# TensorE's two loops over the time steps turn over at another place in the step

## The chip, the cores and the metric

The kernel runs on the 8 cores of one Trainium2 chip. Each core takes 8 of the 64 batch rows and runs the same program on them; the cores exchange nothing. The metric is the device time of one execution in microseconds, set by the slowest core. Before the change it is 488.26 us, the median of 3 runs (487.9 to 490.2).

## What is computed

Two recurrences run one after the other over T = 64 time steps, on 512 features. The first is a GRU cell, whose output is added to the input; its sum `x` then drives a second recurrence, a step of the Runge-Kutta method (RK4) for a pair of states q and p:

```python
gi = x_t @ W_ih + b_ih
gh = h @ W_hh + b_hh
r, z = sigmoid(i_r + h_r), sigmoid(i_z + h_z)
n = tanh(i_n + r * h_n)
h = (1 - z) * n + z * h
x_t = x_t + h

def derivative(q, p):
    dq = q - q**3 / 3 - p + x_t + tanh(q) @ coupling.T + bias
    dp = EPSILON * (q + ALPHA - BETA * p)
    return dq, dp
q, p = rk4_step(q, p)    # four derivatives, each at a point that needs the one before
out_t = x_t + clip(q)
```

The four derivatives of a step follow each other: each needs tanh of the q that the last one gave, times a 512x512 matrix. One step of the second recurrence has thus four stages in a row, and only the GRU's products, which belong to the next time step, are free to be placed between them.

## The kernel before

Features lie on the 128 partitions in KC = 4 chunks, a core's 8 batch rows on the columns. All weights are kept in SBUF as two float16 parts (high and low), and so are the operands; a product of a 128x128 weight tile is a matmul of 32 columns that holds the operand's high and low parts side by side. x @ W_ih is made ahead of the loop for the first half of the steps, and for the second half in 12 pieces (`late_input_row`, L238), one in every second step of the first loop.

TensorE's program is written by hand. A stage (`stage`, L268) is 16 matmuls with the coupling matrix's low part and 16 with its high part into the PSUM banks `cur`; they wait, in halves, for `th_done` (ScalarE's tanh, L409, into `mov`) and for `tl_done` (VectorE's low part of it, L669). After a stage, VectorE takes the sums from PSUM in two operations for each half (`add_low`, `next_q`, both at L589), and ScalarE takes the tanh of that for the next stage. The GRU's products for the next step stand between the stages: 32 matmuls each for `reset_sums` (after the first stage), `update_sums` (after the second) and `candidate_sums` (after the fourth). Between the third and the fourth stage stands nothing, or, in every second step of the first loop, the 12 matmuls of `late_input_row`. Stages alternate between two sets of `cur` and `mov`, by the parity of their number.

Steps 0 and 1 are written out. Steps 2 to 61 are two loops on TensorE alone, the first of 12 turns (MG) with the late input rows, the second of 18 without; a turn has two steps. Steps 62 and 63 are written out again. VectorE, ScalarE and GpSimd run programs that are unrolled over all 64 steps. Since their semaphores count on, TensorE takes the counts of a turn off at its end (`forget`, L337: three decrements, by TensorE's sequencer), so that the waits inside the loop can be for the same small numbers in every turn:

```python
with pe.Fori(0, MG) as m:
    step(0, 1)
    step(4, 2, m)
    forget(2, 8)
```

A turn of the loop thus ends behind `candidate_sums` of its second step: the three decrements at L339 to L341, an addition to the loop's register, a compare-and-branch (both recorded at the loop's line, L344 or L348), in the first loop also a register move; then the first stage of the next step. "Turn-over" below is this stretch of the sequencer. "Fourth stage" is the stage `n + 3` of `step` (L316), before which TensorE waits for the tanh.

Of the kernel before, what the change touches and what calls it, by code (L numbers as in the profile page):

```python
# [48 lines left out]

def gru_fhn(nc, x, cond, w_ih, w_hh, vecs_in, coupling, out):  # L50
    _, NX, KC, CX = x.shape
    B = cond.shape[2]
    HALF_T = CX // B
# [49 lines left out]
    with ctx:  # L103
        def sb(name, shape, dt=F32):
            return ctx.enter_context(nc.sbuf_tensor(name, shape, dt))

        def bank(name):
            return ctx.enter_context(nc.psum_tensor(name, [P, BANK], F32))
# [4 lines left out]
        def sems(*names):  # L113
            return [sem(n) for n in names]
# [28 lines left out]
        mov = [sb("mov0", [P, KC, SLOT], F16), sb("mov1", [P, KC, SLOT], F16)]  # L143
# [9 lines left out]
        cur = [[bank(f"cur{a}{b}") for b in range(2)] for a in range(2)]  # L153
# [14 lines left out]
        rhn_done, npre_done, n_done, hmn_done, zd_done, h_done, hhi_done, hlo_done = sems(  # L168
            "rhn_done", "npre_done", "n_done", "hmn_done", "zd_done", "h_done", "hhi_done", "hlo_done")
# [50 lines left out]
        @block.tensor  # L220
        def _(pe):
            def input_row(out_cols, half, w_hi, w_lo, start):

                for k in range(KC):
                    hi, lo = xhi[:, half, k, :], xlo[:, half, k, :]
                    for e, (wp, xp) in enumerate(((w_hi(k), hi), (w_hi(k), lo), (w_lo(k), hi))):
                        last = nc.tensor.matmul(out_cols, wp, xp, start=start and k == e == 0, stop=False, skip_group_check=True)  # L227
                last.then_inc(gi_sum, 1)

            def input_item(n):  # L230

                for j in range(2):
                    row = ITEM_ROWS[n] + j
                    m = GATE_OF_ROW[row // KC] * KC + row % KC
                    input_row(item_banks[n][:, j * CX:(j + 1) * CX], 0, lambda k: wih[0][:, k, m * P:(m + 1) * P],
                              lambda k: wih[1][:, k, m * P:(m + 1) * P], j == 0)

            def late_input_row(m):  # L238

                pe.wait_ge(x1lo_done, KC)  # L240
                input_row(x_b[0][:, 0:CX], 1, lambda k: wih[0][:, k, bass.ds(m * P, P)],
                          lambda k: wih[1][:, k, bass.ds(m * P, P)], True)

            def gru_sums(bank, at, gate, first, tiles, done=None):

                for i, k in tiles:
                    m = gate * KC + i
                    slot = bank[:, (at + i) * SLOT:(at + i + 1) * SLOT]
                    nc.tensor.matmul(slot[:, WITH_LOW_WEIGHTS], whh[1][:, k, m * P:(m + 1) * P], hmov[:, k, WITH_LOW_WEIGHTS],  # L249
                                     start=first and i == k == 0, stop=False, skip_group_check=True)  # L250
                    last = nc.tensor.matmul(slot[:, WITH_HIGH_WEIGHTS], whh[0][:, k, m * P:(m + 1) * P],  # L251
                                            hmov[:, k, WITH_HIGH_WEIGHTS], start=False, stop=False, skip_group_check=True)
                if done is not None:
                    last.then_inc(done, 1)

            TILES = [(i, k) for i in range(KC) for k in range(KC)]

            def candidate_sums(h_count):
                pe.wait_ge(hlo_done, h_count)
                gru_sums(rn_b, KC, 2, True, TILES)  # L260

            def reset_sums():
                gru_sums(rn_b, 0, 0, False, TILES, rn_sum)

            def update_sums():
                gru_sums(z_b, 0, 1, True, TILES, z_sum)

            def stage(n):  # L268

                banks, t = cur[n % 2], mov[n % 2]  # L270

                def product(wp, m, mh, k, cols, start=False):
                    i = m - HALVES[mh][0]
                    slot = banks[mh][:, i * SLOT:(i + 1) * SLOT]
                    return nc.tensor.matmul(slot[:, cols], wp[:, k, m * P:(m + 1) * P], t[:, k, cols],  # L275
                                            start=start, stop=False, skip_group_check=True)


                for kh, (k0, k1) in enumerate(HALVES):
                    pe.wait_ge(th_done, 2 * n + kh + 1)  # L280
                    for mh, (m0, m1) in enumerate(HALVES):
                        for m in range(m0, m1):
                            for k in range(k0, k1):
                                product(cpl[1], m, mh, k, WITH_LOW_WEIGHTS, start=m == m0 and k == 0)

                for mh, (m0, m1) in enumerate(HALVES):
                    for kh, (k0, k1) in enumerate(HALVES):
                        if mh == 0:
                            pe.wait_ge(tl_done, 2 * n + kh + 1)
                        for m in range(m0, m1):  # L290
                            for k in range(k0, k1):
                                last = product(cpl[0], m, mh, k, WITH_HIGH_WEIGHTS)
                    last.then_inc(cur_sum, 1)


            pe.wait_ge(x0lo_done, 1)
            pe.wait_ge(hlo_done, 1)
            HALF_ITEMS = 2 * ITEMS // 3
            for n in range(HALF_ITEMS):
                pe.wait_ge(wih_lo_done, (1 + n // (ITEMS // 3)) * KC)  # L300
                input_item(n)
            pe.wait_ge(whh_lo_done, KC)
            gru_sums(rn_b, 0, 0, True, TILES)
            for k in range(KC):
                pe.wait_ge(whh_lo_done, KC + k + 1)
                gru_sums(rn_b, KC, 2, False, [(i, k) for i in range(KC)], rn_sum if k == KC - 1 else None)
            pe.wait_ge(wih_lo_done, 3 * KC)
            for n in range(HALF_ITEMS, ITEMS):
                input_item(n)
            for k in range(KC):  # L310
                pe.wait_ge(whh_lo_done, 2 * KC + k + 1)
                gru_sums(z_b, 0, 1, k == 0, [(i, k) for i in range(KC)], z_sum if k == KC - 1 else None)
            pe.wait_ge(cpl_lo_done, KC)
            pe.wait_ge(gi_done, ITEMS)

            def step(n, h_count, input_row_of=None):  # L316

                stage(n)
                reset_sums()
                stage(n + 1)  # L320
                update_sums()
                stage(n + 2)
                if input_row_of is not None:
                    late_input_row(input_row_of)
                stage(n + 3)
                candidate_sums(h_count)

            stage(0)
            candidate_sums(2)
            reset_sums()  # L330
            stage(1)
            update_sums()
            stage(2)
            stage(3)
            candidate_sums(3)
            step(4, 4)
            def forget(h_count, stages):  # L337

                pe.sem_inc(hlo_done, -h_count)  # L339
                pe.sem_inc(th_done, -2 * stages)  # L340
                pe.sem_inc(tl_done, -2 * stages)  # L341

            forget(4, 8)
            with pe.Fori(0, MG) as m:  # L344
                step(0, 1)
                step(4, 2, m)
                forget(2, 8)
            with pe.Fori(0, (LOOP_TO - GI_LOOP_TO) // UNROLL):  # L348
                step(0, 1)
                step(4, 2)  # L350
                forget(2, 8)
            stage(0)
            reset_sums()
            stage(1)
            update_sums()
            stage(2)
            stage(3)
            for n in range(4, 8):
                stage(n)

        @block.scalar
        def _(act):
# [514 lines left out]
```

## Time and profile before

| what | us |
|---|---|
| median of 3 runs | 488.26 (487.9 to 490.2) |
| the profiled execution | 488.29 |
| its longest span of a core, core 0 (first to last instruction) | 486.5 |
| spans of the 8 cores | 483.7 to 486.5 |

The profiled execution is 1.8 us longer than the span of its slowest core, and it lies at the median of the runs. The profile's views are of core 0. A line of a timeline gives the start, the length and the number of instructions that are merged in it, and in square brackets how long the engine had been idle and what ended that; a matmul's length, 0.18 us for one, is mostly its way through the array, and a new one starts every 0.025 us at the full clock. PE is TensorE, PEld its weight loads, PEldq its sequencer, DVE VectorE, ACT ScalarE, POOL GpSimd.

### The profile page before, as it was taken

How to read it: one execution, taken by the hardware profiler on the slowest of the kernel's cores; microseconds unless marked ns; L12 is line 12 of the kernel's file. 1: busy time of each engine (PE TensorE's matmuls, PEld its weight loads, DVE VectorE, ACT ScalarE, POOL GpSimd, SP SyncE). 2: the span in 40 equal slices, each digit the busy share in tenths (PEclk: the TensorE clock that was granted, in tenths of full speed). 3: DMA queues.
4: the chain of work that ended last, by engine and by line, in shares of the span. 5: the costliest groups of instructions: out<-in, count | busy, mean ns of one | idle time of the engine just before them, and what ended most of it. 6: DMA issues, size and time to landing. Idle time of an engine off the chain costs nothing.

```text
span 486.5 us, 37245 instructions; the slowest of 8 cores (483.7 to 486.5 us)
## 1 busy us (share of the span) xinstructions
PE 418.4 (86%) x14624; PEld 403.1 (83%) x14624; DVE 430.5 (88%) x3429; ACT 294.8 (61%) x2039; POOL 221.7 (46%) x914
## 2 busy tenths in 40 slices
PE   0886969999999999999898988889888998888995
PEld 0666868889899988899888988889888898888884
DVE  2666977999999999999999999999999999999996
ACT  3765545666666666666656666666666666666663
POOL 0002763454445444544555545455444554445543
PEclk9988988999999999999999999998899888889997
DMA  6970000000000000000000000000000000000000
GB/s 144 333 218 3 5 3 2 1 12 1 1 1 1 12 1 1 1 13 1 5 3 1 12 1 1 1 13 1 1 2 0 12 1 1 1 12 1 1 1 14
DMA packets 5835, 10.21 MB, mean 21 GB/s; under 512 B 896, under 2 KB 1920, under 8 KB 5760
## 3 DMA queue, kind: packets, MB, share of 16 engines
q1 hardware_dynamic: 5760, 9.47, 6.8%
q14 instruction: 60, 0.49, 0.4%
q8 instruction: 15, 0.25, 0.2%
HBM read 8.42 MB, written 1.05 MB: 19 GB/s over the span
## 4 chain that ended last, share of the span: by engine, by line
PE 82%; DVE 8%; issue 4%; ACT 4%; DMA 2%; POOL 1%; SPq 0%; POOLq 0%; DVEq 0%
PE cur L275 43%; PE rn_b L251 10%; PE rn_b L249 10%; PE z_b L249 5%; PE z_b L251 5%; PE x_b L227 5%; ACT mov L409 3%; PE cur L227 3%; DVE part L589 2%; DVE q L589 2%; DMA xr<-in_x 2%; DVE wih_lo L589 1%; DVE lin L589 1%; DVE mov L669 0%; ACT gi L378 0%
## 5 line engine op out<-in xcount | busy, mean ns | idle before, releaser
L275 PE MATMUL cur<-mov,cpl_lo 128*128 128x32 f16 x4096 | 144.1, 178 | 44.2 <-ACT mov L409 40.8
L275 PEld LDWEIGHTS cur<-mov,cpl_lo 128*128 128x128 f16 x4096 | 122.9, 96 | 53.1 <-ACT mov L409 49.5
L275 PE MATMUL cur<-mov,cpl_hi 128*128 128x32 f16 x4096 | 146.6, 178 | 0.8 <-DVE mov L669 0.7
L275 PEld LDWEIGHTS cur<-mov,cpl_hi 128*128 128x128 f16 x4096 | 125.4, 96 | 1.4 <-DVE mov L669 1.2
L409 ACT ACTIVATE mov<-q 128x16 f16<-128x16 f32 x384 | 79.7, 207 | 65.5 <-DVE q L589 65.5
L249 PE MATMUL rn_b<-hmov,whh_lo 128*128 128x32 f16 x2048 | 119.0, 177 | 0.0
L251 PE MATMUL rn_b<-hmov,whh_hi 128*128 128x32 f16 x2048 | 119.0, 177 | 0.0
L249 PEld LDWEIGHTS rn_b<-hmov,whh_lo 128*128 128x128 f16 x2048 | 108.9, 97 | 0.0
L251 PEld LDWEIGHTS rn_b<-hmov,whh_hi 128*128 128x128 f16 x2048 | 108.8, 96 | 0.0
L589 DVE SCALAR_TENSOR_TENSOR part<-cur,base 128x16 f32<-128x16 f32 x512 | 86.2, 174 | 23.9 <-PE cur L275 22.9
L669 DVE TENSOR_TENSOR mov<-t,mov 128x16 f16<-128x16 f32 x512 | 90.4, 177 | 5.9
L493 POOL TENSOR_TENSOR zs<-zs,zterm 128x32 f32<-128x32 f32 x192 | 48.3, 252 | 77.7 <-ACT zterm L367 77.7
L410 ACT ACTIVATE t<-q 128x16 f32<-128x16 f32 x384 | 76.6, 200 | 0.0
L249 PE MATMUL z_b<-hmov,whh_lo 128*128 128x32 f16 x1024 | 59.8, 178 | 0.0
L251 PE MATMUL z_b<-hmov,whh_hi 128*128 128x32 f16 x1024 | 59.8, 178 | 0.0
L589 DVE SCALAR_TENSOR_TENSOR q<-cur,part 128x16 f32<-128x16 f32 x384 | 58.3, 167 | 0.0
L409 ACT ACTIVATE mov<-qraw 128x16 f16<-128x16 f32 x128 | 26.6, 208 | 51.6 <-DVE qraw L589 51.6
L249 PEld LDWEIGHTS z_b<-hmov,whh_lo 128*128 128x128 f16 x1024 | 54.7, 97 | 0.0
L251 PEld LDWEIGHTS z_b<-hmov,whh_hi 128*128 128x128 f16 x1024 | 54.6, 96 | 0.0
L493 POOL TENSOR_TENSOR lin<-lin,lin_term 128x32 f32<-128x32 f32 x192 | 48.0, 250 | 9.7 <-DVE hn L589 0.4
L589 DVE SCALAR_TENSOR_TENSOR v<-sq,q 128x32 f32<-128x32 f32 x256 | 51.2, 200 | 0.0
L683 DVE TENSOR_TENSOR sq<-q 128x32 f32<-128x32 f32 x256 | 51.0, 199 | 0.0
(78 smaller groups left out, 802.3 us busy)
## 6 DMA issues: line engine op xcount, KB each, us to landing
wih_raw<-in_w_ih SPq DMA_DIRECT2D x12, 256.0 KB, 8.8
whh_raw<-in_w_hh SPq DMA_DIRECT2D x12, 256.0 KB, 8.6
xr<-in_x SPq DMA_DIRECT2D x2, 512.0 KB, 11.0
cpl_raw<-in_coupling SPq DMA_DIRECT2D x4, 256.0 KB, 13.4
out<-y SPq DMA_DIRECT2D x8, 128.0 KB, 2.1
vecs<-in_vecs SPq DMA_DIRECT2D x1, 14.0 KB, 2.2
h<-in_cond SPq DMA_DIRECT2D x1, 16.0 KB, 7.7
```

The costliest lines, as they stand in the source:

```text
L227: last = nc.tensor.matmul(out_cols, wp, xp, start=start and k == e == 0, stop=False, skip_group_check=True)
L249: nc.tensor.matmul(slot[:, WITH_LOW_WEIGHTS], whh[1][:, k, m * P:(m + 1) * P], hmov[:, k, WITH_LOW_WEIGHTS], start=first and i == k == 0, ...
L251: last = nc.tensor.matmul(slot[:, WITH_HIGH_WEIGHTS], whh[0][:, k, m * P:(m + 1) * P], hmov[:, k, WITH_HIGH_WEIGHTS], start=False, stop=Fa ...
L275: return nc.tensor.matmul(slot[:, cols], wp[:, k, m * P:(m + 1) * P], t[:, k, cols], start=start, stop=False, skip_group_check=True)
L409: nc.scalar.activation(mov[n % 2][:, k0:k1, HI], src[:, k0:k1, :], ACT.Tanh).then_inc(th_done, 1)
L410: nc.scalar.activation(t32[:, k0:k1, :], src[:, k0:k1, :], ACT.Tanh).then_inc(t32_done, 1)
L493: return nc.gpsimd.tensor_tensor(flat(o), flat(a), flat(b), op)
L589: return nc.vector.scalar_tensor_tensor(out=o, in0=a, scalar=k, in1=b, op0=op0, op1=op1)
L669: nc.vector.tensor_tensor(mov[n % 2][:, k0:k1, LO], t32[:, k0:k1, :], mov[n % 2][:, k0:k1, HI], ALU.subtract).then_inc(tl_done, 1)
L683: nc.vector.tensor_tensor(flat(sq), flat(q[s]), flat(q[s]), ALU.mult).then_inc(sq_done, 1)
```

## The change

Nothing is computed differently, and no instruction is added to a step. The loops' bodies are cut at another place: a turn now begins with the fourth stage of one step, runs a whole step, and ends with the third stage of the step after it (`two_steps` and `to_third`). Three stages of step 2 move in front of the first loop, and three stages of step 62 move from behind the second loop into it. Since a turn now begins with an odd stage, `stage` gets a second argument, which swaps the two sets of `cur` and `mov`. `forget` is called at the end of a turn as before, and once more, with two decrements, in front of the first loop.

```diff
-            def stage(n):
-
-                banks, t = cur[n % 2], mov[n % 2]
+            def stage(n, turned=0):
+
+                banks, t = cur[(n + turned) % 2], mov[(n + turned) % 2]
...
-            def step(n, h_count, input_row_of=None):
-
-                stage(n)
-                reset_sums()
-                stage(n + 1)
-                update_sums()
-                stage(n + 2)
-                if input_row_of is not None:
-                    late_input_row(input_row_of)
-                stage(n + 3)
-                candidate_sums(h_count)
...
-            step(4, 4)
+            stage(4)
+            reset_sums()
+            stage(5)
+            update_sums()
+            stage(6)
+            stage(7)
+            candidate_sums(4)
             def forget(h_count, stages):
 
-                pe.sem_inc(hlo_done, -h_count)
+                if h_count:
+                    pe.sem_inc(hlo_done, -h_count)
                 pe.sem_inc(th_done, -2 * stages)
                 pe.sem_inc(tl_done, -2 * stages)
 
+            def to_third(n, turned):
+                stage(n, turned)
+                reset_sums()
+                stage(n + 1, turned)
+                update_sums()
+                stage(n + 2, turned)
+
+            def two_steps(input_row_of=None):
+                stage(0, 1)
+                candidate_sums(1)
+                to_third(1, 1)
+                if input_row_of is not None:
+                    late_input_row(input_row_of)
+                stage(4, 1)
+                candidate_sums(2)
+                to_third(5, 1)
+                forget(2, 8)
+
             forget(4, 8)
+            to_third(0, 0)
+            forget(0, 3)
             with pe.Fori(0, MG) as m:
-                step(0, 1)
-                step(4, 2, m)
-                forget(2, 8)
+                two_steps(m)
             with pe.Fori(0, (LOOP_TO - GI_LOOP_TO) // UNROLL):
-                step(0, 1)
-                step(4, 2)
-                forget(2, 8)
-            stage(0)
-            reset_sums()
-            stage(1)
-            update_sums()
-            stage(2)
-            stage(3)
-            for n in range(4, 8):
-                stage(n)
+                two_steps()
+            for n in range(5):
+                stage(n, 1)
```

On TensorE before the change, the end of the second loop's body and what follows it (the branch leads back to a row that reads like the one below it: the first stage of a step; the decrements are not listed):

```order
L249 MATMUL rn_b<-hmov,whh_lo 128x32
L251 MATMUL rn_b<-hmov,whh_hi 128x32
L348 REGISTER_ALU
L348 COMPARE_AND_BRANCH
L275 MATMUL cur00<-mov0,cpl_lo 128x32 [waits th_done]
L275 MATMUL cur00<-mov0,cpl_lo 128x32 x3
L275 MATMUL cur01<-mov0,cpl_lo 128x32 x4
```

The turn-over stands between the last of `candidate_sums` (rn_b) and a step's first stage, which uses the even banks.

The same place of the program after the change (the end of the second loop's body, whose line is now L364):

```order
L275 MATMUL cur00<-mov0,cpl_hi 128x32 [waits tl_done]
L275 MATMUL cur00<-mov0,cpl_hi 128x32 x3
L275 MATMUL cur01<-mov0,cpl_hi 128x32 x8
L364 REGISTER_ALU
L364 COMPARE_AND_BRANCH
L275 MATMUL cur10<-mov1,cpl_lo 128x32 [waits th_done]
L275 MATMUL cur10<-mov1,cpl_lo 128x32 x3
```

The turn-over now stands between a step's third stage (even banks) and its fourth (odd banks), with no other matmul between them.

And after the change, inside that body, the boundary between two steps at which the turn-over stood:

```order
L249 MATMUL rn_b<-hmov,whh_lo 128x32
L251 MATMUL rn_b<-hmov,whh_hi 128x32
L275 MATMUL cur00<-mov0,cpl_lo 128x32 [waits th_done]
L275 MATMUL cur00<-mov0,cpl_lo 128x32 x3
L275 MATMUL cur01<-mov0,cpl_lo 128x32 x4
```

`candidate_sums` and the next step's first stage now follow each other directly at every boundary, as they did before only in the middle of a turn. On the four other engines no instruction moves.

## Rows read from the trace of the kernel before

**Rows 1.** The page: its head, and section 4, the chain of waits by engine
```profile
span 486.5 us, 37245 instructions; the slowest of 8 cores (483.7 to 486.5 us)
...
PE 82%; DVE 8%; issue 4%; ACT 4%; DMA 2%; POOL 1%; SPq 0%; POOLq 0%; DVEq 0%
```
**Rows 2.** Waits of TensorE (engine, line, waited for: total us, times, longest)
```profile
PE cur L275 <- ACT mov L409: 40.8, 83, 0.6
```
**Rows 3.** Timeline of TensorE, third stage to the next step's first, inside a turn
```profile
286.56 0.55 PE L275 MATMUL cur<-mov,cpl_hi 128*128 128x32 f16 x16
287.71 0.58 PE L275 MATMUL cur<-mov,cpl_lo 128*128 128x32 f16 x16 [0.60 <-ACT mov L409]
...
289.37 0.18 PE L251 MATMUL rn_b<-hmov,whh_hi 128*128 128x32 f16 x1
289.39 0.28 PE L275 MATMUL cur<-mov,cpl_lo 128*128 128x32 f16 x5
```
**Rows 4.** Timeline of ScalarE: the tanh for the stages at 287.71 and at 289.39
```profile
287.44 0.21 ACT L409 ACTIVATE mov<-q 128x16 f16<-128x16 f32 x1 [0.21 <-DVE q L589]
...
289.07 0.21 ACT L409 ACTIVATE mov<-qraw 128x16 f16<-128x16 f32 x1 [0.86 <-DVE qraw L589]
```
**Rows 5.** Timeline of TensorE, a turn-over of the second loop
```profile
282.52 0.18 PE L251 MATMUL rn_b<-hmov,whh_hi 128*128 128x32 f16 x1
282.94 0.22 PE L275 MATMUL cur<-mov,cpl_lo 128*128 128x32 f16 x2 [0.24 <-ACT mov L409]
```
**Rows 6.** Timeline of TensorE, a turn-over of the first loop
```profile
145.77 0.18 PE L251 MATMUL rn_b<-hmov,whh_hi 128*128 128x32 f16 x1
146.28 0.28 PE L275 MATMUL cur<-mov,cpl_lo 128*128 128x32 f16 x5 [0.33 <-ACT mov L409]
```
**Rows 7.** Sequencer at L339, 282 to 283 us (ns min/median/max, first to last start)
```profile
L339 PEldq EVENT_SEMAPHORE  x1: 51/51/51, 282.1 to 282.1; - x1
```
**Rows 8.** Sequencer at L339, the first loop's turn-over, 145 to 146.5 us
```profile
L339 PEldq EVENT_SEMAPHORE  x1: 51/51/51, 145.4 to 145.4; - x1
```
**Rows 9.** A third stage's end, then the late row's first sequencer operation (156 to 157)
```profile
156.36 0.55 PE L275 MATMUL cur<-mov,cpl_hi 128*128 128x32 f16 x16
...
L227 PEldq FUSED_REGOPS  x3: 46/46/46, 156.5 to 157.0; - x3
```
**Rows 10.** Timeline: the fourth stages of steps 13, 14, 15, 33 and 62
```profile
144.19 0.56 PE L275 MATMUL cur<-mov,cpl_lo 128*128 128x32 f16 x16
151.04 0.58 PE L275 MATMUL cur<-mov,cpl_lo 128*128 128x32 f16 x16 [0.60 <-ACT mov L409]
158.06 0.20 PE L275 MATMUL cur<-mov,cpl_lo 128*128 128x32 f16 x2
280.86 0.58 PE L275 MATMUL cur<-mov,cpl_lo 128*128 128x32 f16 x16 [0.60 <-ACT mov L409]
475.86 0.58 PE L275 MATMUL cur<-mov,cpl_lo 128*128 128x32 f16 x16 [0.60 <-ACT mov L409]
```
**Rows 11.** Stretches: us, each engine's busy time, TensorE's granted clock, DMA
```profile
81.62:234.20 152.58, 142.47 (x5060) 139.02 (x5061) 140.01 (x1168) 96.67 (x695) 73.82 (x308) 1.00 0.01 4
234.20:475.86 241.66, 215.62 (x8065) 210.18 (x8065) 229.66 (x1910) 149.65 (x1118) 120.99 (x504) 0.94 0.01 4
336.40:339.80 3.40, 3.40 (x131) 3.40 (x131) 2.89 (x24) 1.99 (x16) 2.08 (x9) 0.51 0.01 2
287.71:294.18 6.47, 5.87 (x224) 5.77 (x225) 6.33 (x55) 4.15 (x33) 3.35 (x14) 1.00 0.00 1
334.23:341.29 7.06, 6.22 (x225) 6.02 (x225) 6.47 (x55) 4.14 (x33) 3.39 (x14) 0.76 0.00 1
```
**Rows 12.** DMA: the page's instruction queues, then that of 250 to 470 us
```profile
q14 instruction: 60, 0.49, 0.4%
q8 instruction: 15, 0.25, 0.2%
...
q14 instruction: 30, 0.25, 0.4%
```

## Prediction

> **What bounds the kernel now.** I read the page's chain first, then who waits for whom, then the timeline of TensorE around a turn-over, the sequencer's own records there, and last the stretches with the granted clock. The chain says that TensorE's work makes up 82% of the 486.5 us span [rows 1]: the reader is to see that most of a step is matmuls issued one behind the other, so any pause of TensorE that is not needed by the data is paid in full. The waits [rows 2] give 40.8 us of TensorE idle "until the tanh", 83 times. That one line hides two kinds, and the timeline parts them.
>
> The first kind is real. A step's fourth stage needs the tanh of the third stage's result and nothing stands between the two: the last matmul of the third stage starts at 286.56 + 0.55 - 0.18 = 286.93, the fourth stage at 287.71 [rows 3]. That is 0.78 us from start to start, 0.60 of it shown as idle. The tanh ended at 287.44 + 0.21 = 287.65 [rows 4], 0.06 before, so this wait belongs to the data: sums, two VectorE operations, tanh.
>
> The second kind is the turn-over of the loop. Inside a turn the next step follows without a pause: last matmul of the candidate sums at 289.37, first stage at 289.39 [rows 3], with its tanh over at 289.28 [rows 4]. At the end of a turn the same boundary takes 282.52 to 282.94 = 0.42 us in the second loop [rows 5] and 145.77 to 146.28 = 0.51 in the first [rows 6]. The profile writes these 0.24 and 0.33 us of idle to the tanh as well, but it is the sequencer: it begins the three decrements, the addition and the branch at 282.1 [rows 7] and is through with them when the next matmul comes at 282.94, some 0.85 us later; 145.4 to 146.28 in the first loop, 0.9 us [rows 8]. The part ahead of the last matmul is covered by matmuls already queued; the rest is the pause. The net price is 0.42 - 0.02 = 0.40 us and 0.51 - 0.02 = 0.49 us.
>
> **What the change does to it.** *Removed:* the turn-over between the candidate sums and the next first stage. What is late next there? In the middle of a turn that boundary runs at 0.02 us with the tanh 0.11 us ready [rows 3, 4], so nothing waits behind it; the price comes back whole.
>
> *Added:* the same sequencer work between third and fourth stage, where TensorE waits 0.78 us from start to start anyway. Whether it fits depends on how early the sequencer gets to it. The trace shows that place once: in the first loop the late row's first register operation stands right behind the third stage, and it starts at 156.5, while that stage's last matmul starts at 156.36 + 0.55 - 0.18 = 156.73 [rows 9]. So the sequencer runs about 0.23 us ahead there. The turn-over would end at -0.23 + 0.85 = 0.62 us after the last matmul's start in the second loop and at 0.67 in the first, against 0.78: hidden, with 0.16 and 0.11 us to spare. Bounds: with no lead at all it would end at 0.85 and 0.9 and make the fourth stage late by 0.07 and 0.12 us, together 18 x 0.07 + 12 x 0.12 = 2.7 us; the other end is 0. I take 0, as the lead is read at the very place. Behind the waiting first weight load of the fourth stage stands only that stage, as before, and the decrements at the new place take counts that TensorE has already waited for. No DMA queue and no other engine's program is moved; SyncE, GpSimd, ScalarE and VectorE keep their order.
>
> *The edges.* The entry into the first loop and one more pair of decrements also lie at such a wait: nothing. Steps 62 and 63 keep their work.
>
> **The sum**, against the profiled execution. In the second loop a step inside a turn takes 6.47 us, 287.71 to 294.18 [rows 11]; a step with a turn-over takes 280.86 to 287.71 = 6.85 [rows 3, 10]. Both end in the same wait of 0.60 for the tanh, and neither hands a debt to the next step. The fourth stages of steps 26 and 62 lie 241.66 us apart [rows 10, 11]; 36 steps at 6.47 make 232.9. That is **8.8 us** less. In the first loop the step with the late row takes 151.04 to 158.06 = 7.02 and the one with the turn-over 144.19 to 151.04 = 6.85 [rows 10], without it 6.85 - 0.49 = 6.36. From step 4 to step 26 there are 11 of each, now 152.58 us [rows 11], then 11 x 13.38 = 147.2: **5.4 us** less. The turn-over into step 4 lies ahead of that stretch: **0.5 us**. Together 14.7 us; the profiled execution took 488.29 us, which is the median of the runs within 0.03, so **473.6 us** for both.
>
> Of the 8.8 us, some 1.7 are not the pause itself. In the second loop the granted clock averages 0.94 [rows 11]: 12% of 241.66 us, or 29 us, at the lower level (1.2 instead of 2.4 GHz), in pieces of 3.4 us such as 336.40 to 339.80, so eight or nine of them. A step with such a piece takes 7.06 instead of 6.85 [rows 10, 11], 8 x 0.21 = 1.7 us. What TensorE did before the fall: in that step the wait at 334.23 and the turn-over follow each other at about 2 us, as they do in every turn of the second loop. In the first loop they are 146.28 to 151.04, nearly 5 us, apart [rows 6, 10], and the clock stays at 1.00 for 152 us [rows 11]. After the change there is one pause of 0.60 in 6.47 us, and steps with that pause alone show 1.00 [rows 11]. So I expect the clock to stay up between steps 4 and 62.
>
> **A rule against it.** The loop's code is not fetched anew at a turn: queue q8 moves 15 packets of instructions in the whole run and none from 250 to 470 us, where 16 turns lie; only q14 moves there, 30 packets [rows 12], and the three engines with unrolled programs need new code all the time. The Trainium skill (Runtime: NRT & Kernel Launch, section "Instruction fetch mechanics") says that a taken branch to a target outside the current two pages of instructions stalls until a DMA has brought the target page. By that rule each turn-over would contain a fetch, a stretch that the wait of 0.78 us might not cover. The rows here show none.
>
> **Rivals.**
>
> *The cover is too short* (0.08). The sequencer has no lead behind the third stage, since the last waits for VectorE's low part stand 12 matmuls ahead of its end. For it: those waits hold the sequencer, which they don't at the old place. Against: the 0.23 us above. Time: 473.6 + 2.7 = 476.3.
>
> *The clock keeps falling* (0.08): the wait alone suffices once the steps are shorter. Against: the undisturbed steps and the first loop. Time: 473.6 + 1.7 = 475.3.
>
> *No change* (0.04): the short step lives on slack that the turn-over gives VectorE, which is busy 6.33 of 6.47 us [rows 11]; when every step is short it falls behind, and the wait for the tanh grows by what was removed. Against: the wait is the same 0.60 after a short and after a long step, so VectorE had caught up both times. Time: 488.
>
> *Slower* (0.04): at its new place the branch leads to code that is no longer held, and a packet has to come. Priced from the page: 0.2% of 16 engines' 486.5 us over 15 packets is 1.04 us each [rows 1, 12]. The turn-over then ends 0.62 + 1.04 = 1.66 us after the last matmul, 0.88 too late, 30 times: 26.4 us. Time: 473.6 + 26.4 = 500.0. It decides from the point where a turn-over ends 0.78 + 14.7 / 30 = 1.27 us after the third stage's last matmul. Against: the body has the same length as before, and q8 was silent.
>
> *The change doesn't do what it says:* excluded; in the order of the program the branch stands between the two stages.
>
> **How the numbers follow.** The forecast has 0.76. Its own spread: the lead is read to 0.05 us, the prologue and the edges vary by about a microsecond between cores (spans 483.7 to 486.5 [rows 1]), so 472 to 475. The range adds the first two rivals, whose times lie at 475.3 and 476.3: 471.6 to 476.8, and leaves out the last two (0.08) and the tails. A measurement here tells 0.5%, or 2.4 us, from no change. Faster by more than that: 0.76 + 0.08 + 0.08 = 0.92; same 0.04; slower 0.04.
>
> **What would show it.** Right: every boundary behind the candidate sums at 0.02 us, fourth-stage waits still 0.60, the branch's records lying inside them, steps of 6.47 throughout the second loop, pairs of 13.4 in the first, clock 1.00 from step 4 to step 62, TensorE's waits for the tanh fewer by 30. Wrong: fourth-stage waits over 0.65 with the tanh long over (cover too short), waits over 0.65 that end with a late tanh (VectorE), packets on q8 during the second loop, or stretches at the lower clock in it.

## The result, and the profile after

| | us |
|---|---|
| before, median of 4 runs beside it | 488.26 (487.9 to 490.2) |
| after, median of 4 runs | 474.44 (473.93 to 474.86) |
| ratio after / before | 0.9709, 95% interval 0.9681 to 0.9736 |
| the profiled execution after | 473.93 |
| its longest span of a core, core 1 | 472.1 |

The change takes 13.8 us off, 2.9%. The forecast was 473.6, in a range of 471.6 to 476.8.

The page of the changed kernel: its head, the busy time of each engine, and the chain of waits by engine.

```profile
span 472.1 us, 37247 instructions; the slowest of 8 cores (468.6 to 472.1 us)
...
PE 412.0 (87%) x14624; PEld 400.2 (85%) x14624; DVE 429.8 (91%) x3429; ACT 296.7 (63%) x2039; POOL 221.6 (47%) x914
...
PE 73%; DVE 16%; ACT 4%; issue 3%; DMA 2%; SPq 1%; POOL 1%; POOLq 0%; DVEq 0%
```

The span is 14.4 us shorter than in [rows 1]. The share of TensorE in the chain falls from 82% to 73% and that of VectorE rises from 8% to 16%. VectorE did not become slower: 6.35 us in a step (below), 6.33 before [rows 11]. As I read it, with TensorE's own pauses gone what ends last in a step is more often the data, and the chain goes over VectorE's sums to the tanh.

The waits of TensorE that end with the tanh (engine, line, waited for: total us, times, longest):

```profile
PE cur L275 <- ACT mov L417: 33.2, 55, 0.6
```

Before, that line had 83 waits and 40.8 us [rows 2]. Listed one by one in TensorE's timeline, the 83 were 55 of about 0.6 us and 28 of 0.20 to 0.42 us, and those 28 lie where a loop turns over. After, the 55 are there as they were, and no shorter one.

Now the place to which the turn-over was moved. TensorE's timeline around a turn of the second loop (start, length, work, idle time before it):

```profile
278.64 0.55 PE L275 MATMUL cur<-mov,cpl_hi 128*128 128x32 f16 x16
279.80 0.58 PE L275 MATMUL cur<-mov,cpl_lo 128*128 128x32 f16 x16 [0.60 <-ACT mov L417]
280.22 0.61 PE L275 MATMUL cur<-mov,cpl_hi 128*128 128x32 f16 x16
...
281.46 0.18 PE L251 MATMUL rn_b<-hmov,whh_hi 128*128 128x32 f16 x1
281.48 0.28 PE L275 MATMUL cur<-mov,cpl_lo 128*128 128x32 f16 x5
```

The sequencer's records of that turn-over, the first and the last of its three decrements and the branch (ns of one, start in us):

```profile
L335 PEldq EVENT_SEMAPHORE  x1: 51/51/51, 278.8 to 278.8; - x1
L337 PEldq EVENT_SEMAPHORE  x1: 51/51/51, 279.1 to 279.1; - x1
L364 PEldq COMPARE_BRANCH  x1: 207/207/207, 279.3 to 279.3; - x1
```

And the tanh for which the fourth stage waits:

```profile
279.52 0.22 ACT L417 ACTIVATE mov<-q 128x16 f16<-128x16 f32 x1 [0.21 <-DVE q L597]
```

The third stage's last matmul starts at 278.64 + 0.55 - 0.18 = 279.01. The sequencer begins at 278.8, some 0.2 us ahead of it, and ends its branch at 279.3 + 0.2 = 279.5. The tanh ends at 279.74, and the fourth stage comes at 279.80, 0.79 us after that last matmul, idle for the same 0.60 as in [rows 3]. So the turn-over lies wholly inside a wait that the data set. The boundary that it left, 281.46 to 281.48, takes 0.02 us.

Stretches (us, each engine's busy time, TensorE's granted clock, DMA): fourth stage of step 4 to that of step 26, of step 26 to that of step 62, and one step of the second loop.

```profile
80.14:227.94 147.80, 141.17 (x5060) 138.53 (x5061) 139.78 (x1168) 97.28 (x695) 73.80 (x308) 1.00 0.01 4
227.94:461.35 233.41, 211.67 (x8064) 208.06 (x8065) 228.67 (x1910) 150.78 (x1118) 120.77 (x504) 1.00 0.01 4
279.80:286.28 6.48, 5.88 (x225) 5.78 (x225) 6.35 (x55) 4.19 (x33) 3.35 (x14) 1.00 0.00 1
```

Against [rows 11]: 152.58 to 147.80 is 4.8 us, 241.66 to 233.41 is 8.25 us, and the clock of the second loop is 1.00 instead of 0.94. The way to step 4 is 1.5 us shorter, 0.5 of it the turn-over that lay there; I put the other microsecond down to nothing in the change, as the prologue is the same program and another core is shown: over the eight cores the way to step 4 takes 79.1 to 81.6 us before and 77.2 to 80.1 after. The end behind step 62 takes 0.07 longer. Together 4.8 + 8.25 + 1.5 - 0.07 = 14.4 us, the difference of the spans.

In the first loop, the fourth stages of steps 13 and 14 show what a step costs that had a turn-over:

```profile
140.92 0.56 PE L275 MATMUL cur<-mov,cpl_lo 128*128 128x32 f16 x16
...
147.33 0.58 PE L275 MATMUL cur<-mov,cpl_lo 128*128 128x32 f16 x16 [0.60 <-ACT mov L417]
```

6.41 us, where [rows 10] give 6.85. The fourth stage of step 15, behind a late row, follows at 154.36, so 7.03 us later.

The instruction queues of DMA from 250 to 455 us:

```profile
q14 instruction: 28, 0.23, 0.4%
```

As before [rows 12], q8 is silent while the loop turns.

### The profile page after: what moved, and what is told of

Read it like the earlier page. It is cut to its first block, busy times and chain, and to the rows that moved or that the text cites. A ratio compares the mean times of both kernels' runs of the same rounds, so it can differ in the third digit from the quotient of the medians.

```text
span 472.1 us, 37247 instructions; the slowest of 8 cores (468.6 to 472.1 us)
## 1 busy us (share of the span) xinstructions
PE 412.0 (87%) x14624; PEld 400.2 (85%) x14624; DVE 429.8 (91%) x3429; ACT 296.7 (63%) x2039; POOL 221.6 (47%) x914
## 3 DMA queue, kind: packets, MB, share of 16 engines
HBM read 8.42 MB, written 1.05 MB: 20 GB/s over the span
## 4 chain that ended last, share of the span: by engine, by line
PE 73%; DVE 16%; ACT 4%; issue 3%; DMA 2%; SPq 1%; POOL 1%; POOLq 0%; DVEq 0%
PE cur L275 39%; PE rn_b L249 10%; PE rn_b L251 10%; PE x_b L227 5%; DVE part L597 4%; DVE q L597 3%; PE z_b L251 3%; PE z_b L249 3%; ACT mov L417 3%; PE cur L227 2%; DMA wih_raw<-in_w_ih 2%; DVE mov L677 2%; DVE lin L597 2%; DVE z L597 1%; DVE base L597 1%
## 5 line engine op out<-in xcount | busy, mean ns | idle before, releaser
L418 ACT ACTIVATE t<-q 128x16 f32<-128x16 f32 x384 | 77.2, 201 | 0.0
```

The costliest lines, as they stand in the source:

```text
L418: nc.scalar.activation(t32[:, k0:k1, :], src[:, k0:k1, :], ACT.Tanh).then_inc(t32_done, 1)
```

## The experiments

The theory: at its old place each turn-over of some 0.85 us of sequencer work is paid with what its lead (how far the sequencer runs ahead of TensorE) doesn't cover, and at its new place a wait of 0.78 us covers it with 0.11 to 0.16 us to spare; the clock of the second loop comes back because two pauses 2 us apart become one. The rivals: the gain comes from somewhere else (the other order of the program, the clock alone, one of the loops); the cover is not what hides the turn-over; the loop's code has to be fetched at a turn. "Before" and "after" in the diffs say which kernel was edited.

### More sequencer work at the old place

Three additions to a semaphore that nobody waits for are put into `forget` of the kernel before.

```diff
+        spare = sem("spare")
...
                 pe.sem_inc(tl_done, -2 * stages)
+                for _ in range(3):
+                    pe.sem_inc(spare, 1)
```

> The kernel before with three more semaphore additions in every turn-over (30 turns, and one more time ahead of the loops). The decrements there stand about 0.155 us apart, so a turn-over gets 0.46 us longer. If the turn-over at the old place is paid in full, as the theory says: 30 x 0.46 = 14 us more, 502 us, the pause behind the candidate sums 0.88 us in the second loop. If the old place had hidden part of it, or if the pause came from the tanh and not from the sequencer: under 495 us.

502.29 us (500.94 to 502.54), ratio 1.0272 (1.0255 to 1.0289), 13.65 us over the kernel before on that chip (488.64). TensorE's timeline at a turn of the second loop:

```profile
290.01 0.18 PE L252 MATMUL rn_b<-hmov,whh_hi 128*128 128x32 f16 x1
290.89 0.56 PE L276 MATMUL cur<-mov,cpl_lo 128*128 128x32 f16 x16 [0.70 <-ACT mov L412]
```

The pause grows from 0.42 [rows 5] to 0.88 us, so one addition costs 0.153 us, close to the 0.155 expected, and 13.65 / 30 turns = 0.455 us a turn is what three cost. At the old place what is added to the sequencer's work is paid in full. The releaser is still given as the tanh, though the last tanh for that stage was over at 289.94 + 0.20 = 290.14, 0.75 us before the restart:

```profile
289.94 0.20 ACT L412 ACTIVATE mov<-qraw 128x16 f16<-128x16 f32 x1
```

### The same work at the new place: one addition, then three

The same edit in the changed kernel, with 1 and with 3 additions.

> The changed kernel with one more semaphore addition in every turn-over, 0.155 us. Theory (the turn-over ends 0.6 us after the third stage's last matmul, the wait lasts 0.78): still hidden in the second loop, at most 0.05 us late in the first, so 474.4 to 475.2 us. Rival (the cover is just used up, or only partly there): 30 x 0.155 = 4.7 us more, 479 us.

> The changed kernel with three more semaphore additions in every turn-over, 0.46 us. Theory: the first 0.19 us (second loop) and 0.12 us (first loop) are hidden, the rest is paid: 18 x 0.27 + 12 x 0.34 = 9 us, 483.5 us, with the fourth stage's pause 1.05 us from start to start; if that longer single pause also brings the lower clock back, up to 3 us more. Rival (no limit to the cover, the wait grows with nothing): 474.4 us. Rival (nothing is covered): 474.4 + 14 = 488 us.

One addition: 474.41 us (473.5 to 474.56), ratio 0.9705 (0.9689 to 0.9721), no difference from the changed kernel. Three: 485.14 us (484.65 to 485.47), ratio 0.9927 (0.9911 to 0.9944), 10.7 us over the changed kernel. The turn's fourth stage in TensorE's timeline with one addition:

```profile
292.48 0.55 PE L276 MATMUL cur<-mov,cpl_hi 128*128 128x32 f16 x16
293.63 0.53 PE L276 MATMUL cur<-mov,cpl_lo 128*128 128x32 f16 x14 [0.60 <-ACT mov L420]
```

With three, first a fourth stage in the middle of a turn, then one at a turn:

```profile
278.82 0.55 PE L276 MATMUL cur<-mov,cpl_hi 128*128 128x32 f16 x16
279.98 0.58 PE L276 MATMUL cur<-mov,cpl_lo 128*128 128x32 f16 x16 [0.60 <-ACT mov L420]
...
285.30 0.55 PE L276 MATMUL cur<-mov,cpl_hi 128*128 128x32 f16 x16
286.74 0.57 PE L276 MATMUL cur<-mov,cpl_lo 128*128 128x32 f16 x16 [0.88 <-ACT mov L420]
```

With one, 292.48 + 0.55 - 0.18 to 293.63 is still 0.78 us; in the first loop, where the margin was smaller, it is 0.81 to 0.84, and 0.90 in the first turn. That longer pause does not show in the time: from the fourth stage of step 4 to that of step 26 the core shown takes 147.61 us, where the changed kernel took 147.80.

With three it is 1.07 instead of 0.79 in the turn shown, and 1.05 on average over this core's turns, so some 0.27 of the added 3 x 0.155 = 0.465 us show and some 0.19 are hidden, where the prediction had worked out 0.16 to spare. In the first loop the pause is 1.11 to 1.21, on average 0.36 longer. As pauses that makes 18 x 0.27 + 12 x 0.36 = 9.2 us of the 10.7. The first loop pays less than its pauses: on core 6, whose clock stays up there, the stretch from step 4 to step 26 takes 150.52 us, 2.8 us or 0.26 a turn more than the same core of the changed kernel (147.70); what gives the rest back is open.

```profile
81.25:231.77 150.52, 140.24 (x5060) 137.91 (x5061) 139.61 (x1167) 96.47 (x694) 73.55 (x309) 1.00 0.01 4
```

What is left of the 10.7 goes with the clock, which now falls. On the slowest core, the one that sets the time, it is

```profile
85.00:470.00 385.00, 348.97 (x12882) 343.11 (x12879) 364.38 (x3017) 241.56 (x1777) 191.64 (x796) 0.89 0.01 4
```

and on the others 0.90 to 0.94.

So the wait hides the turn-over, and the margin is one addition wide. A gain from the new order as such would not depend on the turn-over's length.

### A turn-over in the middle of the matmuls

If the turn-over doesn't lie at a wait at all but far from one, the theory says that its price stays and the clock comes back. The loops are cut in the middle of `reset_sums`, 16 of its 32 matmuls on each side.

```diff
+            def reset_first():
+                gru_sums(rn_b, 0, 0, False, TILES[:HALF])
+
+            def reset_rest():
+                gru_sums(rn_b, 0, 0, False, TILES[HALF:], rn_sum)
+
+            def rest_of_step(n, h_count, input_row_of=None):
+                reset_rest()
+                stage(n + 1, 1)
...
+            def two_steps(input_row_of=None):
+                rest_of_step(-1, 1)
...
+                candidate_sums(2)
+                stage(7, 1)
+                reset_first()
+                forget(2, 8)
```

> The loops turn over in the middle of the reset sums, behind the first stage: a third place, where TensorE does not wait for data, and which lies more than 2 us from the wait before the fourth stage on either side. Theory: the pause is paid as at the old place, 18 x 0.40 + 12 x 0.49 = 13 us over the changed kernel, but without the stretches of the lower clock in the second loop, which cost 1.7 us before: 486 to 487 us, granted clock 1.00 from step 4 to step 62. If the lower clock does not depend on the turn-over lying close behind the wait: 488.3 us with eight or so such stretches. If the gain of the change came from the loops' other shape (what is peeled off ahead of and behind them) and not from the place: 474 us.

488.19 us (487.52 to 490.98), ratio 1.0001 (0.9984 to 1.0018): as slow as before. Its waits and the granted clock over the loops:

```profile
PE cur L275 <- ACT mov L438: 33.2, 55, 0.6
PE rn_b L249 <- issue: 8.2, 29, 0.4
```

```profile
85.00:470.00 385.00, 349.18 (x12770) 339.84 (x12767) 362.99 (x2995) 240.93 (x1761) 191.44 (x791) 1.00 0.01 4
```

The line with the tanh is now the same as in the changed kernel, and the pauses of the turn-over have a line of their own, "issue". That confirms the reading of [rows 2]: two kinds in one line. The clock stays at 1.00, as expected, on all eight cores from step 4 to step 62. But the time is 1 to 2 us above what was expected; it is the 488.3 that the rival gave, though without the stretches of the lower clock that the rival put it down to. The timeline of some turns shows where a part of it lies:

```profile
283.64 0.18 PE L251 MATMUL rn_b<-hmov,whh_hi 128*128 128x32 f16 x1
284.09 0.19 PE L249 MATMUL rn_b<-hmov,whh_lo 128*128 128x32 f16 x1 [0.27 <-issue]
...
284.20 0.18 PE L249 MATMUL rn_b<-hmov,whh_lo 128*128 128x32 f16 x1
284.36 0.19 PE L251 MATMUL rn_b<-hmov,whh_hi 128*128 128x32 f16 x1
```

Behind the pause of 0.45 us follows a second one five matmuls later, 284.20 to 284.36. It is there in 6 to 9 of the 18 turns of the second loop, by core, so it makes about a microsecond (6 to 9 times 0.16 - 0.025 us, an estimate). The kernel before shows no such second pause behind its turn-overs. What makes it is open. It makes no idle time that the profile writes down, since a matmul's length covers it.

### One loop alone

Only the second loop is cut at the new place; the first one has the body of the kernel before (`step`, as it was).

```diff
             forget(4, 8)
+            with pe.Fori(0, MG) as m:
+                step(0, 1)
+                step(4, 2, m)
+                forget(2, 8)
             to_third(0, 0)
             forget(0, 3)
-            with pe.Fori(0, MG) as m:
-                two_steps(m)
```

> Only the second loop turns over before the fourth stage; the first keeps the old place. Theory: the second loop's share of the gain is 18 x 0.40 = 7 us of pauses and about 1.7 us of the lower clock, 8.7 together, so 479.5 to 480 us; the first loop's 12 pauses of 0.49 (5.4 to 5.9 us) stay. If the gain came mostly from the edges (entry into the loops, the peeled stages): under 477 or over 485 us.

479.91 us (479.05 to 482.56), ratio 0.9838 (0.9795 to 0.988), which leaves some 2 us either way. The stretches of the two loops, fourth stage of step 4 to that of step 26 and from there to that of step 62, tell it more sharply:

```profile
80.96:233.34 152.38, 142.48 (x5061) 139.03 (x5061) 139.81 (x1168) 96.48 (x695) 73.72 (x308) 1.00 0.01 4
233.34:466.63 233.29, 211.78 (x8064) 207.93 (x8065) 228.15 (x1910) 149.56 (x1118) 120.54 (x504) 1.00 0.01 4
```

The first loop takes what it took before (152.58), the second what it takes in the changed kernel (233.41). The waits for the tanh are 66, 11 more than in the changed kernel.

By the times, the second loop gives 488.04 - 479.91 = 8.1 us, where the prediction had 8.8, and what is left for the first is 479.91 - 474.44 = 5.5, where it had 5.4 + 0.5.

### Bodies that are too long to be held

The rival that gave a slower kernel had the loop's code fetched at a turn. To see its price, the second loop gets bodies of 6 steps, in the kernel before and in the changed one, and then of 4 steps in the changed one.

```diff
-            with pe.Fori(0, (LOOP_TO - GI_LOOP_TO) // UNROLL):
-                step(0, 1)
-                step(4, 2)
-                forget(2, 8)
+            with pe.Fori(0, (LOOP_TO - GI_LOOP_TO) // 6):
+                for s in range(6):
+                    step(4 * s, s + 1)
+                forget(6, 24)
```

> The kernel before with six steps instead of two in a turn of the second loop: 6 turn-overs there instead of 18, at the old place. Theory (the price is that of the turn-over, at whatever distance): 12 x 0.40 = 4.8 us of pauses less and two thirds of the lower clock's 1.7 us, so 482 to 483.5 us, if the longer body needs no fetching. Rival (a body three times as long has to be fetched anew at each turn): packets of instructions on the queue that was silent during the second loop, and 483 us plus whatever those fetches stall TensorE.

```diff
-            with pe.Fori(0, (LOOP_TO - GI_LOOP_TO) // UNROLL):
-                two_steps()
+            with pe.Fori(0, (LOOP_TO - GI_LOOP_TO) // 6):
+                for s in range(6):
+                    stage(4 * s, 1)
+                    candidate_sums(s + 1)
+                    to_third(4 * s + 1, 1)
+                forget(6, 24)
```

> The changed kernel with six steps instead of two in a turn of the second loop. Theory (the turn-over is fully hidden, so fewer of them give nothing): 474.4 us within 0.5 if the body needs no fetching. Rival (each hidden turn-over still costs something that does not show as a wait): up to 12 x 0.1 = 1 us less. Rival (the longer body is fetched anew): slower, with packets on the instruction queue that was silent during the second loop; how much slower says what the change would have cost had its branch led to code that is not held.

The third has 4 in place of 6, and `forget(4, 16)`.

> The changed kernel with four steps instead of two in a turn of the second loop, 9 turns. With six steps the body was fetched anew at each turn: the branch alone took 3.9 to 4.5 us and a second pause of 2.7 us followed, some 7 us for each turn that goes back, five of them. If a body of four steps is still held: 474.4 us within 0.6, the branch 0.21 us, no packets on that instruction queue between the loop's first pass and its last. If it is not: 8 turns x 7 us = 56 us more, up to 530 us; something between means that only a part of the body is fetched.

| | us | ratio to the kernel before |
|---|---|---|
| before, 6 steps a turn | 516.62 (515.15 to 517.66) | 1.0571 (1.0529 to 1.0612) |
| after, 6 steps a turn | 512.35 (511.86 to 515.52) | 1.0502 (1.0452 to 1.0551) |
| after, 4 steps a turn | 525.18 (524.35 to 530.12) | 1.0785 (1.0727 to 1.0843) |

All three are slower, with fewer turn-overs. In the kernel before with 6 steps a turn, the branch of the second loop (ns min/median/max) and queue q8 over the whole run:

```profile
L348 PEldq COMPARE_BRANCH  x6: 79/3749/4684, 268.4 to 498.0; - x6
```

```profile
q8 instruction: 84, 1.38, 1.2%
```

A branch now takes 3.7 us in place of 0.21, and q8 moves 84 packets where it moved 15 [rows 12]. In TensorE's timeline there are two stops, at the branch and 54 matmuls behind it:

```profile
318.56 0.61 PE L275 MATMUL cur<-mov,cpl_lo 128*128 128x32 f16 x16 [4.72 <-issue]
...
321.87 0.21 PE L249 MATMUL rn_b<-hmov,whh_lo 128*128 128x32 f16 x1 [1.69 <-issue]
```

In the changed kernel with 6 steps, its branch, and a turn in TensorE's timeline:

```profile
L364 PEldq COMPARE_BRANCH  x6: 79/4016/4462, 266.6 to 499.2; - x6
```

```profile
312.97 0.55 PE L275 MATMUL cur<-mov,cpl_hi 128*128 128x32 f16 x16
317.83 0.61 PE L275 MATMUL cur<-mov,cpl_lo 128*128 128x32 f16 x16 [4.31 <-issue]
318.28 0.29 PE L275 MATMUL cur<-mov,cpl_hi 128*128 128x32 f16 x5
321.12 0.47 PE L275 MATMUL cur<-mov,cpl_hi 128*128 128x32 f16 x11 [2.55 <-issue]
...
324.85 0.44 PE L275 MATMUL cur<-mov,cpl_hi 128*128 128x32 f16 x11 [0.18 <-issue]
```

The pause at the branch is 317.83 - 313.34 = 4.49 us, 3.7 more than the wait for the tanh; 21 matmuls on there is a second of 2.6 us, and later one of 0.18: 6.5 us a turn that goes back. Five such turns make 32 of the 37.9 us between this kernel and the changed one; the clock is 0.93 here, and I have not taken the other 5 apart. With 4 steps a turn, the same, with queue q8 from 250 to 455 us:

```profile
L364 PEldq COMPARE_BRANCH  x9: 76/3642/3879, 254.5 to 512.5; - x9
...
q8 instruction: 57, 0.93, 1.8%
```

```profile
257.88 0.61 PE L275 MATMUL cur<-mov,cpl_lo 128*128 128x32 f16 x16 [3.59 <-issue]
258.33 0.29 PE L275 MATMUL cur<-mov,cpl_hi 128*128 128x32 f16 x5
261.24 0.48 PE L275 MATMUL cur<-mov,cpl_hi 128*128 128x32 f16 x11 [2.62 <-issue]
```

The same two pauses, in 8 turns, 50.7 us over the changed kernel or 6.3 a turn. At the old place with 6 steps it is (516.62 - 483) / 5 = 6.7 us, against the 483 us expected without a fetch; at the new place 37.9 / 5 = 7.6 and 6.3. The price is of one size at both places, so it belongs to the body's length. A body of 2 steps, some 2 x 225 matmuls and as many weight loads, turns without a packet; one of twice that does not.

The Trainium skill (Runtime: NRT & Kernel Launch, section "Instruction fetch mechanics") has a taken branch wait for a DMA of its target's page when that lies outside the current two pages. For bodies of 4 and 6 steps the runs agree: branches of 3.6 to 4.0 us (medians) and packets on q8. For the body of 2 steps they don't: 900 instructions are more than two pages of the 256 that the same section gives a page, yet q8 was silent; the measurement decides. The section also gives TensorE room for 2048 instructions; a body of 4 steps, some 1800, was not held.

## Why the prediction was right, and where a size was off

**Two kinds of wait in one line.** Right, and shown twice: 55 of 83 waits stay and 28 go, and with the turn-over in `reset_sums` the profile parts them itself. I had said 30 fewer. The line held only 28 of the 30 turn-overs: in the timeline of before, 11 in the first loop and 17 in the second. The one into step 4 stands under "issue" there (0.3 us), and the one that leaves the second loop, whose branch isn't taken, under nothing.

**The lead and the cover.** Right in its mechanism and its size. The lead read at the late row, 0.23 us, is that of the turn-over at its new place, and the margin worked out from it, 0.16 and 0.11 us, is what the runs with one and three additions show: one of 0.155 leaves the second loop's pause as it was and lengthens the first loop's by 0.03 to 0.06 us in all but one turn (by the margin 0 and 0.045), three lengthen them by 0.27 and 0.36 (by the margin 0.305 and 0.355).

**The clock.** Right for this kernel: 1.00, the level of 2.4 GHz, from step 4 to step 62 on all eight cores. The reason that I gave, two pauses about 2 us apart, is at most half borne out. For it: with the turn-over in `reset_sums`, farther from the wait, the same pauses bring no fall. Against its being the whole: with one pause of 1.05 us on average in every second step and 0.78 in the others the clock is 0.89 to 0.94, by core. And the first experiment, the kernel before with three additions, has these two stretches on the core shown, step 4 to step 26 and step 26 to step 62:

```profile
81.95:240.32 158.36, 143.08 (x5060) 139.59 (x5061) 140.41 (x1168) 97.09 (x695) 74.08 (x308) 0.98 0.01 4
240.32:489.83 249.51, 215.18 (x8064) 209.75 (x8065) 229.81 (x1910) 150.42 (x1118) 121.49 (x504) 0.96 0.01 3
```

In its second loop, where pauses of 0.78 and 0.88 us follow each other, the clock falls less than with 0.78 and 0.42 (0.94 [rows 11]); in its first loop it falls too, where it stayed at 1.00 before and the pauses lie nearly 5 us apart. And in the runs with one addition and with the second loop alone, one core of eight shows one fall of 3.4 us in the second loop, with no pause but the changed kernel's. What decides is open.

**The first loop's term.** Forecast 5.4 us, measured 4.8. The mis-sized step is the turn-over's net price of 0.49: the step became 6.41 and not 6.36. The first stage behind the boundary, in the changed kernel:

```profile
149.01 0.55 PE L275 MATMUL cur<-mov,cpl_lo 128*128 128x32 f16 x16
149.42 0.58 PE L275 MATMUL cur<-mov,cpl_hi 128*128 128x32 f16 x16
```

The second half of the same stage in the kernel before, and the last of VectorE's low parts of the tanh in the changed kernel:

```profile
146.68 0.56 PE L275 MATMUL cur<-mov,cpl_hi 128*128 128x32 f16 x16
...
149.31 0.16 DVE L677 TENSOR_TENSOR mov<-t,mov 128x16 f16<-128x16 f32 x1
```

From first to last matmul it takes 149.01 to 149.42 + 0.58 - 0.18 = 149.82, 0.81 us. In the kernel before, behind the pause, it took 0.78: it started at 146.28 [rows 6], and its second half at 146.68, 0.56 us long, so that the last matmul started at 147.06. I read this as the low parts of the tanh being ready by then: without the pause the last of them ends at 149.31 + 0.16 = 149.47, when that second half has already begun. So the pause gave back 0.03 of itself, where the prediction had it give back nothing; the other 0.02 is within what the timeline's hundredths tell. The step with the late row took 7.03 instead of 7.02.

**The second loop's term.** Forecast 8.8, measured 8.25: 36 steps of 6.48 instead of 6.47 on the core shown, 0.5 us together (233.0 to 233.6 us for the 36 steps over the eight cores, where the sum had 232.9). The prologue's microsecond, which was not forecast, makes up for most of both misses, so that the profiled execution came out 0.3 us from the sum; that closeness is luck. The median of the runs lies 0.8 us over the forecast.

**The slower rival.** Rightly held unlikely, but wrongly priced: I gave a fetch 1.04 us, one packet, and a kernel of 500 us. A turn-over that fetches costs over 6 us, as the bodies of 4 and 6 steps show; 28 of them (30 turn-overs, less the two that leave a loop) would have made 474.4 + 28 x 6.3 = 651 us, an estimate from the run with 4 steps. The price of one packet is not the price of a stop: the sequencer halts twice, and with 4 steps a turn of some 32 us moves about nine packets (an estimate from the 57 in 205 us). **No change**, by VectorE, is out: the wait stays 0.60 with VectorE busy for 6.35 of 6.48 us.

What was left untried is filling the remaining 0.60 us before the fourth stage with the GRU's matmuls: their order and VectorE's 6.35 us of work in a step of 6.48 stand against it. None of the experiments was faster than the changed kernel; with one addition it was the same.

## What to carry to other kernels

Put a loop's turn-over where its engine waits for data anyway, and read from the trace how far the sequencer runs ahead at that place: lead plus wait must cover the whole of the decrements, addition and branch (here 0.2 + 0.78 against 0.85 us). A pause that stands in a list of waits under another engine's name need not be that engine's: compare the releaser's end with the restart, 0.06 us for a real wait here, and look at the same boundary where no loop turns. Before a body is made longer to save turn-overs, look whether its instructions are still held: from 2 to 4 steps a turn cost 51 us, to save turn-overs that cost 0.4 to 0.5 us each at the old place and nothing at the new.

## What the runs showed of the hardware that was not expected

- A taken branch back to the head of a body of 4 or 6 steps took 3.3 to 4.7 us on the cores shown, and behind it the engine stopped once more: for 2.6 us, 21 matmuls on, in the changed kernel, and for 1.7 us, 54 matmuls on, in the kernel before.
- With the turn-over in the middle of `reset_sums`, a third to a half of the turns had a second pause of about 0.16 us, five matmuls on. At the old place there was none.
- Programs whose pauses differ by a few tenths of a microsecond were granted different clocks: with a pause of 0.78 us in each step of 6.48, it was 1.00 from step 4 to step 62 on all eight cores; with every second of them at 1.05, 0.89 to 0.94 from 85 to 470 us.
- The compare-and-branch takes 0.207 to 0.220 us where it is taken (up to 0.26 in a loop's first turn) and 0.08 where it isn't. The Trainium skill (Advanced Engine Details and Errata, section "Control Flow Timing") gives about 0.108 us; the traces show twice that for the one and less for the other.
